# Loading token rows and feature-major x apart, in deeper slots, in a gated cross-attention and mixture-of-experts kernel

## The diff under test

The host passes x as token rows and, separately, as feature-major x (x_turned). Token rows get eight slots and are asked for five batches ahead, as soon as the store from that slot is done; x2 is written over the rows in place. Feature-major x gets two slots, which later hold the normalized rows of the tiles. The context of batch n+4 is asked for after the readout of batch n. In the second stage the gathers use the eight slots and run five tiles ahead. Loops turn over 8 batches or tiles in place of 4. The cast of the output indices is written as a maximum with 0.

```diff
-TURN = 4
+TURN = 8
...
-        x_sb = sb("x_sb", [P, 4, XW])
+        x_sb = sb("x_sb", [P, 8, D])
...
-        x2 = sb("x2", [S, 2, D])
+        x2 = x_sb[0:S, :, :]
...
+        xT_sb = rn[:, :, 0:KC * S]
...
-            def load(j):
-                sp.dma_start(x_sb[:, j.slot(4), :], x[bass.ds(j.times(1), 1), :, :].rearrange("o p w -> p (o w)")
-                             ).then_inc(x_ld[j.slot(4)], 16)
+            def load_x(j):
+                sp.dma_start(x_sb[0:S, j.slot(8), :], x_rows[bass.ds(j.times(S), S), :]).then_inc(x_ld[j.slot(8)], 16)
+
+            def load_turned(j):
+                sp.dma_start(xT_sb[:, j.slot(2), :], x_turned[bass.ds(j.times(P), P), :]).then_inc(xT_ld[j.slot(2)], 16)
+
+            def load_ctx(j):
                 rows_of = ctx[bass.ds(j.times(1), 1), :, :].rearrange("o (p c) d -> p (o c) d", c=MC)
                 sp.dma_start(ctx_sb[0:MAIN, chunks(j), :], rows_of[0:MAIN, :, :]).then_inc(ctx_ld[j.slot(4)], 16)
                 sp.dma_start(ctx_sb[MAIN:MP, chunks(j), :], rows_of[MAIN:MP, :, :]).then_inc(ctx_ld[j.slot(4)], 16)
...
 
                 sp.dma_start(w_raw[:, w.slot(2), :], w_exp[bass.ds(w.times(P), P), :]).then_inc(w_ld[w.slot(2)], 16)
 
-            load(Count(0))
+            load_x(Count(0))
+            load_ctx(Count(0))
+            load_turned(Count(0))
             sp.wait_ge(st1_ok, 1)
-            load(Count(1))
+            load_x(Count(1))
+            load_turned(Count(1))
+            load_ctx(Count(1))
             load_w(Count(0))
-            sp.wait_ge(xnT_ok, 1)
-            load(Count(2))
+            sp.wait_ge(xc_ok, 1)
+            load_x(Count(2))
+            load_turned(Count(2))
+            load_ctx(Count(2))
             sp.wait_ge(ctx_ld[1], 32)
+            load_x(Count(3))
             load_w(Count(1))
-            load(Count(3))
+            load_ctx(Count(3))
+            load_x(Count(4))
...
-            def next_w(i):
-                sp.wait_ge(w_lo_ok, i.times(1, 1))
-                load_w(i.plus(2))
+            def next_turned(n):
+                sp.wait_ge(xc_ok, n.times(1, 2))
+                load_turned(n.plus(3))
 
             def keep(i):
                 sp.wait_ge(x2_ok, i.times(1, 1))
-                sp.dma_start(mid[bass.ds(i.times(S), S), :], x2[:, i.slot(2), :]).then_inc(mid_st[i.slot(2)], 16)
-
-            def batch(i):
-                next_w(i)
-                keep(i)
-                load(i.plus(4))
+                sp.dma_start(mid[bass.ds(i.times(S), S), :], x2[:, i.slot(8), :]).then_inc(mid_st[i.slot(8)], 16)
+
+            def next_x(n):
+                if n.at_least(3):
+                    sp.wait_ge(mid_st[n.plus(-3).slot(8)], n.plus(-3).rounds(8) * 16 + 16)
+                load_x(n.plus(5))
+
+            def next_w(n):
+                sp.wait_ge(w_lo_ok, n.times(1, 1))
+                load_w(n.plus(2))
+
+            def next_ctx(n):
+                sp.wait_ge(read_mm, n.times(1, 1))
+                load_ctx(n.plus(4))
+
+            def batch(n):
+                next_turned(n)
+                if n.plus(5).within(B):
+                    next_x(n)
+                if n.at_least(1):
+                    keep(n.plus(-1))
+                next_w(n)
+                next_ctx(n)
 
             run(sp, 0, B - 5, batch, loop_to=TAIL)
...
-            for t in range(4):
+            for t in range(8):
                 load_list(Count(t))
...
-                b = t.slot(4)
+                b = t.slot(8)
                 now = gathering.number(t)
-                if t.at_least(4):
-                    pool.wait_ge(y_ok, now - 4)
-                elif t.at == 0:
-                    for s in range(2):
-                        pool.wait_ge(mid_st[s], 16 * (SNAP // 2))
-                if not t.at_least(4):
-                    pool.wait_ge(x2_ok, B - 3 + t.at)
+                if t.at_least(8):
+                    pool.wait_ge(y_ok, now - 8)
+                else:
+                    pool.wait_ge(mid_st[b], 16 * (B // 8))
...
             def tile(i):
 
-                if i.plus(4).within(TILES):
-                    gather(i.plus(4))
+                if i.plus(5).within(TILES):
+                    gather(i.plus(5))
...
-                if j.at_least(2):
-                    dve.wait_ge(mid_st[a], j.rounds(2) * 16)
                 dve.wait_ge(rscale_ok, j.times(1, 1))
                 dve.wait_ge(read_mm, j.times(1, 1))
-                dve.scalar_tensor_tensor(x2[:, a, :], read_ps, rscale[:, a:a + 1], x_sb[0:S, j.slot(4), 0:D],
+                dve.scalar_tensor_tensor(x2[:, j.slot(8), :], read_ps, rscale[:, a:a + 1], x_sb[0:S, j.slot(8), :],
                                          ALU.mult, ALU.add).then_inc(x2_ok, 1)
...
-                dve.tensor_tensor(xc[:, :, 0:S], x_sb[:, j.slot(4), D:XW].rearrange("p (k s) -> p k s", k=KC),
+                dve.wait_ge(xT_ld[j.slot(2)], j.rounds(2) * 16 + 16)
+                dve.tensor_tensor(xc[:, :, 0:S], xT_sb[:, j.slot(2), :].rearrange("p (k s) -> p k s", k=KC),
                                   mean_ps.rearrange("p (k s) -> p k s", k=1).to_broadcast([P, KC, S]), ALU.subtract
```

More of the change, by code:

```diff
@@ L105, in run, with build @@
         body(Count(n))
-def build(nc, x, ctx, mask, small, w_exp, b_exp, out):
-    B, D = x.shape[0], out.shape[1]
-    S = out.shape[0] // B
+def build(nc, x, x_turned, ctx, mask, small, w_exp, b_exp, out):
+    B, S, D = x.shape
     M = ctx.shape[1]
@@ L135, in build @@
     SNAP = TAIL - 2
-    EARLY = -(-(SNAP * S - E * (P - 1)) // P) // TURN * TURN
+    EARLY = -(-(SNAP * S - E * (P - 1)) // P) // 4 * 4
     NO_TOKEN = N
@@ L141, in build @@
     assert M == MC * MP and MP <= P and KC * S + E <= 512 and REGION >= N + P and B % TURN == 0 and S < P
-    assert TAIL + 2 * TURN == B and 2 * TURN < EARLY < TILES
-    XW = D + KC * S
-    assert x.shape[2] == XW and x.shape[1] == P
+    assert TAIL + TURN == B and TURN < EARLY < 2 * TURN < TILES
+    x_rows = x.rearrange("b s d -> (b s) d")
     mid = nc.dram_tensor("mid_rows", (N + 1, D), F32, kind="Internal").ap()
@@ L252, in build @@
         li = sb("li", [P, TILES, 4])
-        take = sb("take", [P, 4], U32)
+        take = sb("take", [P, 8], U32)
         put = sb("put", [P, 4], U32)
-        rows, biases, res = x_sb[:, :, 0:D], ctx_sb[:, 0:E, E:], ctx_sb[:, E:E + 4, E:]
+        rows, biases, res = x_sb, ctx_sb[:, 0:E, E:], ctx_sb[:, E:E + 4, E:]
         rn = sb("rn", [P, 2, D])
+        xT_sb = rn[:, :, 0:KC * S]
         rnT_hi, rnT_lo = (part[:, :, :].rearrange("p k m -> p (k m)")[:, 0:2 * D].rearrange("p (a d) -> p a d", a=2)
@@ L290, in build @@
         w_hi_ok, w_lo_ok = sem("w_hi_ok"), sem("w_lo_ok")
-        x_ld = [sem(f"x_ld{i}") for i in range(4)]
+        x_ld = [sem(f"x_ld{i}") for i in range(8)]
+        xT_ld = [sem(f"xT_ld{i}") for i in range(2)]
         ctx_ld = [sem(f"ctx_ld{i}") for i in range(4)]
         fill_st, zero_st = sem("fill_st"), sem("zero_st")
-        mid_st = [sem(f"mid_st{i}") for i in range(2)]
+        mid_st = [sem(f"mid_st{i}") for i in range(8)]
         list_st = [sem(f"list_st{i}") for i in range(4)]
-        list_ld = [sem(f"list_ld{i}") for i in range(4)]
-        row_ld = [sem(f"row_ld{i}") for i in range(4)]
+        list_ld = [sem(f"list_ld{i}") for i in range(8)]
+        row_ld = [sem(f"row_ld{i}") for i in range(8)]
         out_st = [sem(f"out_st{i}") for i in range(4)]
@@ L419, in load_list @@
                 base = sp.value_load(tile_base[0:1, bass.ds(t.times(1), 1)], min_val=0, max_val=LIST - P)
-                if t.at_least(4):
-                    sp.wait_ge(take_ok, t.times(1, -3))
+                if t.at_least(8):
+                    sp.wait_ge(take_ok, t.times(1, -7))
                 sp.dma_start(li[:, bass.ds(t.times(1), 1), :].rearrange("p o c -> p (o c)"), lst[bass.ds(base, P), :]
-                             ).then_inc(list_ld[t.slot(4)], 16)
+                             ).then_inc(list_ld[t.slot(8)], 16)
             for s in range(4):
@@ L433, in load_bias @@
                 sp.dma_start(biases[:, e, :], b_exp[e:e + 1, :].to_broadcast([P, D])).then_inc(b_ld, 16)
+            next_turned(Count(B - 4))
+            keep(Count(B - 5))
             next_w(Count(B - 4))
-            keep(Count(B - 4))
-            next_w(Count(B - 3))
             sp.wait_ge(read_mm, B - 3)
@@ L440, in _ @@
                 load_bias(e)
-            keep(Count(B - 3))
+            keep(Count(B - 4))
+            next_w(Count(B - 3))
             sp.wait_ge(read_mm, B - 2)
@@ L444, in _ @@
                 load_bias(e)
-            keep(Count(B - 2))
+            keep(Count(B - 3))
             sp.wait_ge(read_mm, B - 1)
@@ L448, in _ @@
                 load_bias(e)
+            keep(Count(B - 2))
             keep(Count(B - 1))
-            for t in range(4, EARLY):
+            for t in range(8, EARLY):
                 load_list(Count(t))
-            for s in range(2):
-                sp.wait_ge(mid_st[s], 16 * (B // 2))
```

(82 more changed lines are left out.)

## What the kernel has to compute

```python
def attend(x, memory, mask):
    scores = einsum('bsd,bmd->bsm', layernorm(x), memory) / sqrt(D)
    attn = softmax(where(mask[:, None, :], scores, -1e30))
    return einsum('bsm,bmd->bsd', attn, memory)    # zero where nothing is valid
def ffn(x, Wg, W, b):
    probs = softmax(x @ Wg)
    combine = one_hot(argmax(probs)) * probs       # one expert per token
    return einsum('bsed,bse->bsd', einsum('bsh,ehd->bsed', x, W) + b, combine)
x = x + tanh(g_xattn) * attend(x, ctx, mask)
x = x + tanh(g_ffn) * ffn(layernorm(x), Wg, W, b)
```

## The kernel as it stood

| what | before |
|---|---|
| median time | 410.06 us (409.22 to 412.69) |
| profiled execution's own time | 410.83 us |
| its span in the profile | 408.7 us |
| PE busy | 367.6 us (90%) |
| DVE busy | 313.2 us (77%) |
| POOL busy | 247.6 us (61%) |
| ACT busy | 206.1 us (50%) |
| share of the chain that ended last: DMA | 37% |
| of that, x_sb<-in_x | 32% |
| share of the chain: DVE, PE | 22%, 17% |

### Profiler output for the unedited kernel

The page is one execution under the profiler, slowest core; times in us unless marked ns, Lnnn a source line. Parts: engine busy times, 40 slices in busy tenths (PEclk is TensorE's granted clock), DMA queues, the critical chain, the costliest instruction groups (busy, mean ns, idle before and its releaser), DMA issues.

```text
span 408.7 us, 9327 instructions
## 1 busy us (share of the span) xinstructions
PE 367.6 (90%) x1956; PEld 292.7 (72%) x1957; DVE 313.2 (77%) x1055; ACT 206.1 (50%) x488; POOL 247.6 (61%) x451
## 2 busy tenths in 40 slices
PE   7899998999999898998998889878899999999980
PEld 6678777776777677766766668666677777887860
DVE  4477998798888878987789996886787667777660
ACT  3367566555656565655646556543244444444410
POOL 5265775666666656665666656774655666666730
PEclk9799999999999999999999998999899999999996
DMA  8959899978989888988878887482554544444410
GB/s 248 292 154 257 213 220 234 225 208 207 236 219 206 224 211 225 205 222 213 208 189 205 228 221 193 119 272 62 127 166 130 167 150 155 141 128 154 148 59 0
DMA packets 31953, 76.01 MB, mean 186 GB/s; under 512 B 10579, under 2 KB 11095, under 8 KB 31929
## 3 DMA queue, kind: packets, MB, share of 16 engines
q1 hardware_dynamic: 25112, 59.13, 56.7%
q0 software_dynamic: 6624, 16.58, 13.1%
q10 hardware_dynamic: 192, 0.03, 0.1%
HBM read 60.45 MB, written 17.10 MB: 190 GB/s over the span
## 4 chain that ended last, share of the span: by engine, by line
DMA 37%; DVE 22%; PE 17%; issue 10%; POOL 5%; SPq 3%; DVEq 2%; ACT 1%; POOLq 1%; ACTq 0%
DMA x_sb<-in_x 32%; DVE x L844 5%; DVE st L779 5%; POOL out_rows L618 3%; PE score_ps L1241 3%; PE score_ps L1242 3%; PE score_ps L1243 3%; DMA x_sb<-mid_rows,take 3%; SPq L409 2%; DVE ctxT_lo L987 2%; POOL x_sb L609 2%; DMA li<-token_list 1%; PE read_both L1206 1%; PE ctx_ps L1227 1%; PE ctx_ps L1141 1%
## 5 line engine op out<-in xcount | busy, mean ns | idle before, releaser
L1206 PE MATMUL read_both<-ctx_sb,turned 125*112 125x264 f32 x192 | 61.7, 404 | 7.7 <-ACT ctx_sb L701 5.1
L1141 PE MATMUL ctx_ps<-ident,ctx_sb 125*128 125x125 f32 x378 | 57.8, 283 | 10.4 <-DMA ctx_sb<-in_ctx 6.7
L1241 PE MATMUL score_ps<-w_hi,ctxT_hi 128*128 x140 | 58.9, 421 | 2.0 <-DVE ctxT_lo L928 2.0
L1207 PE MATMUL read_both<-ctx_sb,turned 125*112 125x256 f32 x192 | 57.9, 383 | 0.0
L648 ACT ACTIVATE ctxT_hi<-ctx_ps 128x375 fp32r<-128x375 f32 x95 | 42.4, 485 | 28.6 <-PE ctx_ps L1141 28.5
L1242 PE MATMUL score_ps<-w_hi,ctxT_lo 128*128 x140 | 56.0, 400 | 0.0
L1243 PE MATMUL score_ps<-w_lo,ctxT_hi 128*128 x140 | 55.8, 399 | 0.0
L1141 PEld LDWEIGHTS ctx_ps<-ident,ctx_sb 125*128 125x128 f32 x378 | 39.8, 141 | 20.8 <-DMA ctx_sb<-in_ctx 9.8
L540 POOL DMA_INDIRECT token_list<-pay,pos x32 | 32.2, 1008 | 36.5 <-DVE pos L907 34.7
L609 POOL DMA_INDIRECT x_sb<-mid_rows,take x35 | 34.9, 996 | 30.1 <-DVE ctx_sb L947 15.3
L987 DVE TENSOR_TENSOR ctxT_lo<-ctx_ps,ctxT_hi 128x375 fp32r<-128x375 f32 x95 | 48.7, 541 | 2.7 <-ACT ctxT_hi L648 2.5
(11 more groups left out here) (145 smaller groups left out, 836.1 us busy)
## 6 DMA issues: line engine op xcount, KB each, us to landing
ctx_sb<-in_ctx SPq DMA_DIRECT2D x32, 682.5 KB
x_sb<-in_x SPq DMA_DIRECT2D x32, 480.0 KB, 5.5
w_raw<-in_L_ffn_W SPq DMA_DIRECT2D x32, 256.0 KB, 5.8
mid_rows<-x SPq DMA_DIRECT2D x32, 224.0 KB, 3.0
ctx_sb<-in_ctx SPq DMA_DIRECT2D x32, 79.2 KB
ctx_sb<-in_L_ffn_b SPq DMA_DIRECT2D x8, 256.0 KB, 5.3
li<-token_list SPq DMA_DIRECT2D x35, 2.0 KB, 1.8
x_sb<-mid_rows,take POOLq DMA_INDIRECT x35, 3.5
```

The source lines that it names most:

```text
L1141: last = pe.transpose(ctx_ps(j, k)[:, c * MP:(c + 1) * MP], ctx_sb[0:MP, MC * j.slot(4) + c, E + k * P:E + (k + 1) * P], ident[0:MP, 0:MP])
L1206: pe.matmul(read_a, weight, values[:, 0:E + HALF], start=(c == 0), stop=(c == MC - 1))
L1207: last = pe.matmul(read_b, weight, values[:, E + HALF:], start=(c == 0), stop=(c == MC - 1))
L1241: pe.matmul(y_ps[a][:, :], hi, w_hi[:, chunk], start=(k == 0), stop=False)
```

## On the chip

Run time went down by 5.1%.

The changed kernel takes 389.04 us, the median of 4 runs (387.59 to 392.17), against 409.75 us for the kernel before (409.22 to 412.69, 4 runs). The ratio is 0.9491, with a 95% interval of 0.9415 to 0.9566.

The account below looks back on a forecast made before the run. The prediction took the ring through x to bound the batches, with TensorE next and DMA close behind, and TensorE as nearly full in the tiles. 410 - 12 (batches) - 2 (tiles) + 1 (list loads) = 397 us, range 390 to 405 us.

Parts of the forecast that it names:

- The ring of x: Batches: x requested, landing 5.61 us later, statistics 0.70, x2 0.76, next request; 8.67 us lap, which the change cuts.
- TensorE's floor: Batches: TensorE busy 37.38 of 40 us, so a batch falls from 8.05 to about 7.5 us, at most 16 us in all.
- three quarters of it: Batches: 12 us counted of the at most 16 us, as DMA is close behind at a share of 0.90.
- the gathers' wait for the result four tiles before: Tiles: gathers stood 15.7 us behind x_sb; eight slots remove that, but TensorE is nearly full, so 2 us gain.
- eight loads of token lists in place of four: Seam from batches to tiles: list loads issued ahead of the last batches cost an estimated 1 us.
- The way to the other side: Batches: DMA too slow for smaller packets, loads queue before context, 0.2 us more each, about 416 us; slower chance 0.07.

## Review

### Why the prediction was wrong, point by point

**The main cause of the outcome.** The forecast was 397 us and the time 389.04 us. 14.5 of the 23.0 us of the shorter span come from the batches (the forecast counted 12), 7.0 us from the tiles (it counted 2) and 1.5 us from the start (it counted none). The 1.5 us are not clear of chance: in two other kernels with this same start the first x2 came at 23.8 and 25.9 us, against 24.7 us here and 26.2 us before. In the batches the cause is that x comes in two transfers and the feature-major part is no longer asked for behind the store of x2 (x2 is the sum of a batch's readout and x). With only these two steps put into the kernel before, the 31 laps from the first to the last x2 took 235.4 us, against 249.6 us before and 235.1 us with the whole change; with x in two transfers, both still behind x2, they took 238.6 us. Before, 480 KB of x and then the context had to be asked for and to land between one x2 and a later one; without the 224 KB of feature-major x that work is done before TensorE and VectorE are through with theirs.

**The ring of x was read rightly, and its cure only half.** The forecast said that the request for x, its landing, its statistics and the next x2 set the pace, and that deep slots and an early request cut this ring. The ring was there: with the request for the token rows alone put back behind x2 the changed kernel took 1.6% more than the kernel before, and the statistics waited 31.8 us for x. But to cut it was not needed. With the rows and the context both asked for behind x2 again, and the gathers as before, a lap from x2 to x2 stayed at 7.35 us (8.15 before; means from batch 4 to 14). To shorten the ring was enough: the rows then landed 4.4 us after their request, where the whole of x had taken 5.5 us (medians). The lead of five batches adds little to the pace, 0.07 us a lap between that run and the changed kernel (7.28 us); it pays at the end of the batches, where a lap was 16.0 us without it. The Trainium skill, in DMA: Bandwidth & Descriptors, section Two DMAs through the same engine are not ordered, says that descriptors in one queue of an engine start in order. The runs fit that: rows asked for behind a context and feature-major x took 5.2 us to land (median), and rows asked for right ahead of a context 4.4 us.

**TensorE's floor was set too high.** The forecast took TensorE's busy share, 37.38 of 40 us, as the floor of a batch: 7.5 us, at most 16 us in all, and then only three quarters of it, 12 us. The laps went to 7.23 us, with TensorE at 39.74 of 40 us, both at a granted clock of 1.00. In these traces the busy sum of TensorE with waits in between came out above what its work needs: the same 1,956 matmuls are 367.6 us busy before and 357.8 us after, at a granted clock of 0.974 and 0.982 over the span. The Trainium skill, in Perfetto Trace Analysis, section Identifying the Most-Contended Engine, says that matmul busy share is not a good measure of how near its limit a kernel is, as matmuls are pipelined. This case agrees: the work that filled an estimated 7.5 us by the busy share fits in 7.23 us. VectorE is near its limit there too (37.76 of 40 us, and it waits for no other engine from 60 to 133 us), so that 7.23 us is TensorE's floor is not shown. At that pace 31 laps would give 249.6 - 31 x 7.23 = 25.5 us. Of this 3.9 us went in one lap, at the turn of VectorE's loop of eight batches, 2.6 us in one lap behind the loads of the token lists, and 4.4 us in three laps of 9.5, 8.5 and 8.2 us shortly before it, which left about 14.5 us. In those three laps VectorE also works out which tile belongs to which expert: from 200 to 220 us it is busy 19.07 of 20 us, and TensorE 17.51 us. So TensorE was not what set the pace in every batch.

**The tiles were mis-sized, and this missed most.** The forecast counted 2 us for the gathers' wait for the result four tiles before, because TensorE was "nearly full" at 45.10 of 50 us. They became 7.0 us shorter, and TensorE is now at 49.36 of 50 us in the same stretch behind the last x2: the 4.9 us of idle time stood in the forecast's own row, and all but 0.6 us of it could be had. With only the gathers put back to four tiles ahead and behind the result of tile t-4 the tiles took 119.3 us in place of 114.7 us, so by that run 4.6 us of the 7.0 are the gathers, lost in the first tiles. With the rows and the context put back behind x2 too it was 116.9 us, 2.2 us more than in the changed kernel, so the share of the gathers lies between 2.2 and 4.6 us. Some 2 us more lie between the last x2 and the first result (7.5 us before, 5.4 us after, and 5.7 us with the gathers put back); which of the other parts brings it was not tried.

**The end of the batches.** The forecast counted 1 us for eight loads of token lists in place of four, and gave no row for it; in the kernel before the four held SyncE for 3.77 us. The last eight laps before the tiles took 63.5 us, against 62.7 us before, so the gain of the batches stops there. The queue of SyncE in the changed kernel (start us, duration us) shows it:

```profile
223.34 8.80 SPq L450 DMA_DIRECT2D li<-token_list  x8
232.19 0.43 SPq L377 DMA_DIRECT2D rn<-in_x_turned  x1
```

For 8.8 us no other request goes out, and feature-major x is asked for behind it; one lap there is 9.8 us long, 2.6 us over the 7.23 us. With the request for the context alone put back behind x2 that lap is 18.0 us, and the time 396.7 us: that is what the early request for the context is worth.

**The way to the other side did not come.** The forecast feared that smaller packets would slow the transfers and the context would queue. There are more packets (36,067, 31,953 before), and the DMA share in the batches is 0.82 to 0.90 from 60 to 220 us, but TensorE's wait for the context fell from 6.7 to 0.3 us.

### What to carry to other kernels

When a ring through a transfer sets the pace, look first at what is in the transfer that its waiter doesn't need: here a transfer that served two readers made the earlier reader wait for the later one's bytes (5.5 us to landing for 480 KB, 4.4 us for the 224 KB that the statistics need). When one ring is shortened, look for the next one through the same point; here the context took the place of x until the feature-major part was moved too. Read the floor of a waiting engine from its work in a stretch where it doesn't wait, look whether another engine is as full there, and count its idle share in a stage as gain that may be had, not as being full.

### What the runs showed of the hardware that was not expected

One turn of a loop of eight batches cost VectorE more than all turns of a loop of four. With loops of eight, in the changed kernel, VectorE stood still for 3.86 us with nothing that the profile shows to wait for, and the lap from batch 14 to 15 was 11.15 us in place of 7.23 us. The timeline:

```profile
137.67 0.75 DVE L871 SCALAR_TENSOR_TENSOR x_sb<-read_both,rscale,x_sb 112x512 f32<-112x512 f32 x1 [3.86 <-issue]
```

In the five other kernels with loops of eight it stood still for 3.80 to 4.79 us there, and the same lap was 11.05 to 13.53 us. In the kernel before, whose loops are of four, it stood still so for 0.5 us at each of five turns, 2.4 us in all. With x in two transfers and feature-major x asked for early in that kernel, the laps at a turn were 7.8 to 8.1 us among laps of 7.2 to 7.7 us. The changed kernel also moves 0.47 MB of instructions in its two instruction queues, against 0.27 MB before. That the code of the next turn is loaded in that pause was not tried.
